# Row loads of a graph network's aggregations on one queue instead of two

### What does this kernel compute?

```python
h = h @ W                                   # GCN, three rounds
msg = h[src] * norm[:, None]
out = jax.ops.segment_sum(msg, dst, num_segments=n) + b
...
msg = edge_weight[:, None] * x[src]         # GIN
agg = jax.ops.segment_sum(msg, dst, num_segments=N)
...
msg_sum = jax.ops.segment_sum(x[src], dst, num_segments=N)   # SAGE
```

### What was edited?

Every 44th tile is loaded by rows, so 16 tiles of a pass in place of 22, and GpSimd gathers 766. SyncE issues all of the row loads (2048 a pass) one after the other, and waits only for a free row slot. ScalarE issues none: it counts the released batches and the landed ones, the landed batch running eight ahead of the released one.

```diff
-        EVERY = 33
+        EVERY = 44
+        COUNT_LAG = 8
+        ROW_LOAD = 16
...
-        def release_slots(act, steps, which, source):
+        def release_slots(act, steps):
             act.wait_ge(past_loaded, 48)
-            act.wait_ge(plan_t_made, ROW_INDEX_MADE)
-            act.wait_ge(stored, table_stored(which))
-            kept = []
             last = TILE_BATCHES - NBATCH
-            for j in range(last):
...
-                act.wait_ge(steps.done, past[j % REGS])
-                act.sem_inc(slots_free, 1)
-                for u in range(1, NROW, 2):
-                    part = j - (row_batch(u) - SPAN - BEFORE_RELEASE)
-                    if 0 <= part < SPAN:
-                        fetch_rows(act, mybir.EngineType.Activation, steps.nth, u, part, source, kept)
+            for b in range(TILE_BATCHES):
+                j = b - COUNT_LAG
+                if 0 <= j < last:
...
+                    act.wait_ge(steps.done, past[j % REGS])
+                    act.sem_inc(slots_free, 1)
+                act.wait_ge(batch_here[b % NBATCH], batch_value(steps.nth, b))
+                for u in range(NROW):
+                    if b == row_batch(u):
+                        act.wait_ge(row_tile_here[u % ROW_SLOTS], 16 * P)
+                        act.sem_clear(row_tile_here[u % ROW_SLOTS])
+                act.sem_inc(landed[steps.nth], 1)
...
-            def count_batches(steps, which, source):
+            def fetch_rows(steps, which, source):
                 sp.wait_ge(stored, table_stored(which))
-                for b in range(TILE_BATCHES):
-                    sp.wait_ge(batch_here[b % NBATCH], batch_value(steps.nth, b))
...
-                    sp.sem_inc(landed[steps.nth], 1)
...
+                for j in range(NROW):
+                    slot = j % ROW_SLOTS
+                    into = all_slots[:, ROW_SLOT + slot, :].bitcast(U8)
+                    if j >= ROW_SLOTS:
+                        sp.wait_ge(slots_free, steps.released(row_batch(j - ROW_SLOTS)))
+                    for e in range(P):
+                        if e % ROW_LOAD == 0:
+                            rows = nc.values_load_multi_w_load_instructions(...)[1]
+                        sp.dma_start(into[e:e + 1, :], flat[:, bass.ds(rows[e % ROW_LOAD], D * 4)]
+                                     ).then_inc(row_tile_here[slot], 16)
```

More of the change, by code:

```diff
@@ L165, in build @@
         ROW_MAGIC = ceil_div(1 << 16, EVERY)
[L166 to L169, removed]
         assert all((t * ROW_MAGIC) >> 16 == t // EVERY for t in range(NT + 1))
@@ L484, in build @@
         row_index_here = sem("row_index_here")
-        sync_rows = [sem(f"sync_rows{i}") for i in range(5)]
-        scalar_rows = [[sem(f"scalar_rows{i}{k}") for k in range(2)] for i in range(3)]
+        row_tile_here = [sem(f"row_tile_here{k}") for k in range(ROW_SLOTS)]
         def row_batch(j):
             return (ROW_TILES[j] - j) // BATCH
[L492 to L511, removed]
         qsrc_here = [sem(f"qsrc_here{i}") for i in range(Q_SLOTS // GROUP)]
@@ L588, in load_bases @@
                              "the plan takes the smaller of the block and the last base", WINDOW)
-        def release_slots(act, steps, which, source):
+        def release_slots(act, steps):
             act.wait_ge(past_loaded, 48)
-            act.wait_ge(plan_t_made, ROW_INDEX_MADE)
-            act.wait_ge(stored, table_stored(which))
-            kept = []
             last = TILE_BATCHES - NBATCH
-            for j in range(last):
[L598 to L601, removed]
-                act.wait_ge(steps.done, past[j % REGS])
-                act.sem_inc(slots_free, 1)
-                for u in range(1, NROW, 2):
-                    part = j - (row_batch(u) - SPAN - BEFORE_RELEASE)
-                    if 0 <= part < SPAN:
-                        fetch_rows(act, mybir.EngineType.Activation, steps.nth, u, part, source, kept)
+            for b in range(TILE_BATCHES):
+                j = b - COUNT_LAG
+                if 0 <= j < last:
+                    if j % REGS == 0:
+                        n = min(REGS, last - j)
+                        first = BATCH * j + BATCH - 1
+                        past = load_waits(mybir.EngineType.Activation, PLAN, first, (n - 1) * BATCH + 1, NW, BATCH)
+                    act.wait_ge(steps.done, past[j % REGS])
[6 more added lines that the diff above has]
+                act.sem_inc(landed[steps.nth], 1)
         FIRST_POW = DC // 8
@@ L617, in sync @@
         def sync(sp):
-            def count_batches(steps, which, source):
+            def fetch_rows(steps, which, source):
                 sp.wait_ge(stored, table_stored(which))
-                kept = []
-                for b in range(TILE_BATCHES):
-                    sp.wait_ge(batch_here[b % NBATCH], batch_value(steps.nth, b))
-                    for j in range(NROW):
-                        if b == row_batch(j):
-                            sp.wait_ge(*rows_here(steps.nth, j))
-                    sp.sem_inc(landed[steps.nth], 1)
[L628 to L633, removed]
+                flat = source.rearrange("n d -> (n d)").bitcast(U8).rearrange("(a n) -> a n", a=1)
+                for j in range(NROW):
[5 more added lines that the diff above has]
+                        if e % ROW_LOAD == 0:
+                            rows = nc.values_load_multi_w_load_instructions(
+                                plan_reg[ROW_BASE + j:ROW_BASE + j + 1, e:e + ROW_LOAD], engines=[mybir.EngineType.SP],
+                                min_val=0, max_val=(N - 1) * D * 4,
+                                skip_runtime_bounds_check_because="sources are numbers of nodes")[1]
+                        sp.dma_start(into[e:e + 1, :], flat[:, bass.ds(rows[e % ROW_LOAD], D * 4)]
+                                     ).then_inc(row_tile_here[slot], 16)
             flat_row = dst_in.rearrange("(a e) -> a e", a=1)
@@ L703, in sync @@
             sp.wait_ge(plan_t_made, ROW_INDEX_MADE)
-            count_batches(passes[0], 0, table[0])
+            fetch_rows(passes[0], 0, table[0])
             sp.wait_ge(att_rows_here, 16 * SR)
@@ L714, in sync @@
             for nth in range(1, 4):
-                count_batches(passes[nth], nth, table[nth % 2])
+                fetch_rows(passes[nth], nth, table[nth % 2])
             sp.wait_ge(src_kept, 32)
@@ L723, in sync @@
             store(table[1], Y, norm_sage.normed, norm_sage.before)
-            count_batches(passes[4], 5, table[1])
+            fetch_rows(passes[4], 5, table[1])
             for g, (lo, hi) in enumerate(groups):
@@ L1204, in scalar @@
             for layer in range(1, 3):
-                release_slots(act, passes[layer - 1], layer - 1, table[(layer - 1) % 2])
+                release_slots(act, passes[layer - 1])
                 def start(g, layer=layer):
@@ L1214, in scalar @@
                 dense_copies(act, gcn[layer], 1, ACT.Relu, start, bias=gcn_bias[:, layer - 1:layer])
-            release_slots(act, passes[2], 2, table[0])
+            release_slots(act, passes[2])
             def keep_gin(g):
@@ L1230, in scalar @@
             keep_gin(NGR - 1)
-            release_slots(act, passes[3], 3, table[1])
+            release_slots(act, passes[3])
             dense_copies(act, gin_1, 1, ACT.Copy)
@@ L1277, in norm_of_row @@
                 act.activation(nrm[:, lo:hi], nrm[:, lo:hi], ACT.Sqrt).then_inc(square_root, 1)
-            release_slots(act, passes[4], 5, table[1])
+            release_slots(act, passes[4])
             dense_copies(act, sage_dense, 2, ACT.Copy, norm_of_row)
```

### What did one profiled run look like?

How to read it: one execution, slowest core, us unless ns; L and a number is a source line. 1 busy time by engine, 2 the same in 40 slices (tenths; PEclk the granted TensorE clock), 3 DMA queues, 4 the chain that set the end, 5 groups by cost and what they waited for, 6 DMA issues and landing times.

```text
span 8116.5 us, 111111 instructions
## 1 busy us (share of the span) xinstructions
PE 3978.4 (49%) x19975; PEld 2841.9 (35%) x20158; DVE 3159.7 (39%) x8280; ACT 1064.5 (13%) x2896; POOL 4633.0 (57%) x4696
## 2 busy tenths in 40 slices
PE   2344444344444344444334444578888872444445
PEld 1233333233333333333223333445555552233234
DVE  7223222222223223222422322368888875222223
ACT  1000000000000000000100000056666662000001
POOL 7655556555655555555555555456666644555553
PEclk7566666666666656555556666789999996565567
DMA  2111111211111111111111111145555541111111
GB/s 71 51 42 41 43 42 44 55 43 41 43 42 42 52 43 42 42 42 42 53 40 42 42 41 43 38 110 127 128 127 128 128 103 37 42 41 42 43 41 42
DMA packets 409749, 467.51 MB, mean 58 GB/s; under 512 B 116193, under 2 KB 317123, under 8 KB 409075
## 3 DMA queue, kind: packets, MB, share of 16 engines
q0 software_dynamic: 149008, 306.61, 14.9%
q1 hardware_dynamic: 215124, 132.51, 6.5%
q10 hardware_dynamic: 44958, 21.26, 1.0%
HBM read 434.53 MB, written 27.81 MB: 57 GB/s over the span
## 4 chain that ended last, share of the span: by engine, by line
issue 32%; ACTq 25%; SPq 19%; PE 16%; DVE 5%; another core or an unknown queue 2%; DMA 1%; ACT 0%; POOL 0%; DVEq 0%
ACTq L510 19%; SPq L510 16%; ACTq L503 3%; PE psum L1090 3%; PE psum L1125 3%; PE psum L1101 2%; ACTq L574 2%; PE psum L1083 2%; SPq L503 2%; PE psum L1012 1%; PE psum L1076 1%; PE psum L1068 1%; SPq L627 1%; PE psum L1047 1%
## 5 line engine op out<-in xcount | busy, mean ns | idle before, releaser
L870 POOL DMA_INDIRECT pool<-table,src_col x3800 | 3634.3, 956 | 2652.0 <-ACTq L603 1416.1
L1047 PE MATMUL psum<-pool 128*128 x8300 | 1908.2, 403 | 3438.7 <-SPq L627 1623.5
L1047 PEld LDWEIGHTS psum<-pool 128*128 128x128 f32 x8300 | 1670.1, 294 | 3926.9 <-issue 3917.1
L1828 DVE TENSOR_TENSOR work<-work,psum 128x1024 f32 x520 | 634.7, 1221 | 4394.9 <-PE psum L1053 1727.3
L1838 DVE TENSOR_SCALAR pool<-iota_f,rel_col,ew_col 128x128 f32<-128x128 f32 x3320 | 894.7, 358 | 9.9 <-DMA table<-work 3.9
L842 POOL DMA_INDIRECT gath<-table,src_col x520 | 515.7, 992 | 347.0 <-PE psum L1076 222.6
L1037 PE MATMUL psum<-zero_rows,iota_b 128*128 128x512 bf16 x1029 | 485.3, 569 | 32.1 <-DVE work L1828 26.5
L1053 PE MATMUL psum<-zero_rows,iota_b 128*128 128x512 bf16 x868 | 442.3, 589 | 34.5 <-issue 33.5
L842 POOL DMA_INDIRECT ew_col<-table,src_col x312 | 299.2, 959 | 162.4 <-PE psum L1076 82.5
L1308 ACT ACTIVATE pool<-psum 128x512 f32<-128x512 f32 (+1 forms) x104 | 55.5, 561 | 2531.4 <-issue 2449.1
L1090 PE MATMUL psum<-pool,weights 128*128 128x512 f32 x416 | 232.4, 641 | 249.2 <-issue 249.2
(11 more groups left out here) (247 smaller groups left out, 3823.7 us busy)
## 6 DMA issues: line engine op xcount, KB each, us to landing
pool<-table SPq DMA_DIRECT2D x7040, 0.5 KB
pool<-table ACTq DMA_DIRECT2D x7040, 0.5 KB
pool<-table,src_col POOLq DMA_INDIRECT x3800
pool<-edge_attr SPq DMA_DIRECT2D x832, 64.0 KB
pool<-step_masks SPq DMA_DIRECT2D x624, 48.0 KB
pool<-rel_rows SPq DMA_DIRECT2D x208, 128.0 KB
table<-work ACTq DMA_DIRECT2D x48, 256.0 KB
gath<-table,src_col POOLq DMA_INDIRECT x520
```

The source lines that it names most:

```text
L870: gp.indirect_dma_start(out=gath_ring[:, i % RING, :], out_offset=None, in_=source[:, :], in_offset=bass.IndirectOffsetOnAxis(ap=src_col[: ...
L1047: pe.matmul(window_sums(w)[:, bass.ds(places[s % REGS], 1), :].rearrange("p a d -> p (a d)"), hot_ring[:, s % HOT_RING, :], all_slots[:, b ...
L1828: v.tensor_tensor(into, into, window_sums(a), ALU.add).then_inc(steps.added, 1)
```

### What were the times without the change?

| | before |
|---|---|
| median of three runs | 8130.64 us |
| profiled execution's own time | 8118.33 us |
| its span | 8116.5 us |
| GpSimd busy | 4633.0 us (57%) |
| TensorE busy | 3978.4 us (49%) |
| gathers, line 870 | 3800, of 956 ns |
| row loads, line 510 | 7040 by SyncE, 7040 by ScalarE |
| GpSimd's gathers waiting for ScalarE's count, line 603 | 1416.1 us |
| TensorE's products waiting for SyncE's count, line 627 | 1623.5 us |
| chain that ended last | issue 32%, ScalarE's queue 25%, SyncE's queue 19%, TensorE 16% |

### What happened to the run time?

Slower: a run takes 25.3% more time than it did.

The changed kernel took 10191.88 us, the median of 8 runs (10186.63 to 10203.3); the kernel before, beside it, 8134.33 us (8121.15 to 8147.95, 8 runs). The ratio is 1.2533, with a 95% interval of 1.2519 to 1.2546: slower by 2058 us, or 412 us in each of five passes.

A forecast was written before the change was run, and what follows sets the result against it. The prediction held the aggregations bound by the two queues that issue rows. It took 1545 us a pass after the change, 315 us more than 1230, five times, +1575 us: 9700 us, range 8800 to 10250 us, slower at 0.90.

The forecast's parts named there:

- The price of a row beside GpSimd's gathers and in its pauses: SyncE's row issue: 2.6 us a row while GpSimd gathers without a pause, 0.43 us when it has nearly stopped.
- The 1.3 us that the prediction worked out from the pass before: SyncE's price of a row beside short bursts of gathers: 724 rows beside 936 us of gathers, 684 in 294 us of pauses.
- How the gathers would fall: GpSimd's 942 us of gathers a pass: in long runs 1667 us a pass, in short bursts with pauses 1511 us.
- the sum for long runs: SyncE's pass: 362 rows beside 942 us of gathers, the other 1686 at 0.43 us in 725 us, 1667 us in all.
- the 936 us that the prediction gives for 760 x 1.23: GpSimd's gathers in a pass of the kernel before, at the pace of 49 in 60 us.
- What the counts standing between rows had cost: ScalarE's counts: with row loads gone from between them, releases and landings are counted at once; a pass may be near 1400 us.
- The prediction's two sums: SyncE's row issue and GpSimd's gathers in a pass: 1667 us with long runs, 1511 us with short bursts.
- its guess of 1400 us: A pass of the changed kernel without the counts between the rows may be near 1400 us.
- The way to the other side: SyncE issues all 2048 rows at 0.43 us, 880 us; GpSimd's 942 us set the pass; kernel near 6755 us; chance of faster 0.08.
- the forecast's cause, GpSimd's gathering: SyncE's row issue: a row's price depends on what GpSimd does meanwhile, 2.6 us while it gathers, 0.43 us when nearly stopped.

### Why was the prediction right, and where its size was off?

**The main cause.** SyncE has to issue 128 loads for each of 16 row tiles in a pass, and it can't do so at speed while GpSimd issues its indirect gathers. Beside them a row took 1.65 us (24 rows in 39.5 us), in GpSimd's pauses 0.43 us (88 rows in 38 us). With the gathers replaced by plain loads of as many bytes, SyncE issued the same 2048 rows of a pass in 841 us and the kernel took 6273.79 us (ScalarE issuing them) or 6280.18 us (GpSimd issuing them), in place of 1603 us and 10191.88 us. With indirect gathers of rows in order it was 1606 us and 10200.26 us. The pass stretches until GpSimd has idled long enough for SyncE to catch up.

**The price of a row beside GpSimd's gathers and in its pauses.** The prediction read 2.6 us and 0.43 us. The second was met exactly. The first was the price of a row once gathers have run without a pause for a while, and was too high for a whole run of them: in the changed kernel a row took 0.7 us in the first 10 us of a run of 32 gathers (14 rows) and 2.9 us in its last 20 us (7 rows), 1.65 us over all of it. So the price depends on how long the gathers have been running. The 1.3 us that the prediction worked out from the pass before, with its short bursts of gathers, fits that.

**How the gathers would fall.** This is the term that was mis-sized. The prediction gave 1667 us a pass if they came in long runs and 1511 us if in short bursts, said that without counts between the rows it might be near 1400, and took 1545. The kernel grew by 412 us a pass, so a pass of 1230 us became about 1642, where 315 us more was forecast. The gathers came in long runs: 32 in a row, a pause of 5.6 us, 12 more, then a pause of 38 us. The long runs follow from the change itself. Once a row tile is whole, TensorE goes through the batches that had waited behind it, the slots come free, and GpSimd fills them almost without a break, just while SyncE should issue the next row tile. Before, both queues gave eight rows after each batch, and GpSimd's pauses were many and short.

That the sum for long runs, 1667 us, came so near is in part luck. With 1.65 us in place of 2.6 it gives 1577 us. The gathers' pace of 1.26 us in place of 1.23 adds 17 us, SyncE's start 15 us behind the first gather and the last gather's end 21 us behind the last row add 36, and with them it is 1630 us; from its first gather to its last, the pass took 1638 us. (The 936 us that the prediction gives for 760 x 1.23 are 935, which changes nothing.) The 10191.88 us lie within the predicted 8800 to 10250 us, 58 us below its upper end.

**What the counts standing between rows had cost.** The change takes the rows from between the counts. The prediction's two sums put no saving on that, as TensorE can't pass a row tile that isn't whole; only its guess of 1400 us did, and the 1545 us taken lie below the mean of the two sums, 1589. The sums had it right: GpSimd's wait for free slots rose from 1416.1 to 3401.1 us although ScalarE issued no row any more. With 22 row tiles of every 33rd tile kept and all rows on SyncE, the kernel took 11660.98 us against 8101.7 us, so giving up the second queue, with the new order of ScalarE's counts, costs 3559 us; six row tiles fewer give back about 1469 us. The relief of ScalarE is inside the first number and was not measured alone.

**The way to the other side.** It was that SyncE would issue at 0.43 us throughout, and the kernel end near 6755 us. (Its own terms, 1230 less 942 us a pass, make 288 and not 275 us, and so 6690 us.) It didn't come so, since SyncE was slow with nothing standing between its rows. The price itself is real: 0.41 us a row, once nothing indirect runs on GpSimd. And the forecast's cause, GpSimd's gathering, was wider than what the runs showed: with GpSimd filling a tile for 802 of 841 us, or issuing plain loads on the gathers' own queue, SyncE stayed at 0.41 us.

The Trainium skill says on its page "DMA: Bandwidth & Descriptors", in the section "Issuing engines are not separate DMA queues", that issuing on several engines saves only the issuing sequencer's time, "which is usually small relative to the DMA itself". Here it isn't small: for 512-byte rows that time is what sets the pass, 841 us for 2048 rows at best and 1603 us beside the gathers.

**What stays open.** How an indirect DMA on GpSimd holds up SyncE isn't shown. On SyncE a register move, which moves no data, is slowed as the load is (both 691 ns at the median in the last 20 us of the run of gathers, in place of 29 and 228 ns), so it isn't the load's transfer alone. The delay sets in about 10 us into a run of gathers; why only then isn't shown either.

### What carries over to other kernels?

Price the issue of small DMAs in the stretch where they will run, with the same neighbours busy: the same row cost 0.43 us in a pause and 1.65 us beside 32 indirect gathers in a row. Where two engines share a job through a wait, work out which pattern of runs and pauses the change will cause. The mean of the old pattern (0.81 us a row, SyncE's 1408 rows from 213 to 1356 us of the first pass before) came near the new mean of 0.78 us, where there is more pause time for each row and a row beside the longer runs of gathers costs more; but it isn't a price to rely on: with 22 row tiles on the one queue the mean was 0.68 us, with 7 it was 1.19 us. And once a queue is the limit, the count of its instructions is the lever: with 7 row tiles a pass in place of 16 the kernel took 7772.74 us, 0.9588 of the kernel before.

### What did the runs show of the hardware?

- Issuing indirect DMAs on GpSimd slows the issuing queue of SyncE: a move there took 29 ns in a pause or beside plain loads, and 691 ns at the median in a stretch of 32 gathers. The delay sets in with the run of gathers: a row took 0.7 us in its first 10 us and 2.9 us in its last 20 us.
- ScalarE's queue was slowed alike in the kernel before: 700 ns for a move and for a load while 49 gathers ran, against 29 and 231 ns at the median of the whole run.
- So was TensorE's queue: in the last 20 us of that stretch of 32 gathers a register instruction ahead of its products took 700 ns at the median, and with GpSimd's plain loads in place of the gathers not one of 7300 took more than 83 ns. What that cost the pass wasn't measured.
- A plain load by GpSimd on the same queue, with the same packets and bytes, slowed nothing on SyncE: its longest load of 2048 took 315 ns, also while GpSimd issued 69 loads in 38 us and the core moved 131 GB/s. Nor did fills of 1.19 us each, back to back. But VectorE's operation that makes a one-hot matrix took 1168 ns at the median beside the fills, and 340 ns without them.
- A plain load of 64 KB occupied GpSimd for 534 ns, the indirect gather for 955 ns, and with indices in order still 947 ns.

The rows for ScalarE's queue in the kernel before, 1480 to 1540 us:

```profile
L510 ACTq MOVE pool<-table x16: 6/700/710, 1499.9 to 1531.7; - x16
L510 ACTq DMA_DIRECT2D pool<-table x16: 15/700/732, 1500.0 to 1533.1; - x16
```

And for TensorE's queue, first in the changed kernel from 869.5 to 889.5 us, then in the whole run with GpSimd's plain loads:

```profile
L1025 PEldq FUSED_REGOPS  x10: 699/700/710, 870.2 to 884.2; - x10
```

```profile
L1024 PEldq FUSED_REGOPS  x7300: 42/74/83, 215.7 to 6245.1; - x198
```
